# Rebuilding the preparation of an LSTM kernel: which engine makes the forms of Wx and the sums of Wh, and four steps from float32

## The diff under test

GpSimd keeps only its maxima over partitions. VectorE makes the forms of Wx, in halves: T1 and T3 between the loads, T2 and T4 later. ScalarE takes a sum of absolute values of each chunk of Wh in place of VectorE's maximum. The largest value of Wx is shared as soon as it is there. Four steps instead of two take their part of x from the float32 x and Wx, so the seven products begin with the third pair of x (q = 2), and the last two forms and the last chunk of Wh are cut behind step 0. In the loop, one semaphore counts all seven ScalarE results of a step, one the three products of VectorE, and the four small operations of a block's scales are spread among the other work of the block's last step. ScalarE runs a small tanh first of all. `nth(q)` is q - 1 and `taken(q)` holds from q = 2 on.

```diff
-        W_ORDER = ((0, "B11"), (1, "B21"), (2, "B22"), (6, "T3"), (4, "T1"), (5, "T2"), (3, "T4"))
+        W_ORDER = ((0, "B11"), (1, "B21"), (4, "T1"), (5, "T2"), (6, "T3"), (2, "B22"), (3, "T4"))
+        W_PLACE = {k: place for place, (k, _) in enumerate(W_ORDER)}
         def half(tile, a):
...
-        w_form = (w_block(0, 0), w_block(1, 0), w_block(1, 1), w_block(1, 0), w_block(0, 1), t2, t3)
+        w_form = (w_block(0, 0), w_block(1, 0), w_block(1, 1), w_block(1, 0), t1, w_block(0, 1), t3)
...
-            pe.wait_ge(bias_placed, 2)
+            pe.wait_ge(bias_placed, TB)
             for ch in range(NCH):
                 pe.wait_ge(wx_loaded[ch], 16 * NJ)
                 raw = by_tile(wx_raw[:, ch])
-                for s in range(2):
+                for s in range(TB):
                     for j in range(NJ):
                         mm = add(Z[s][L * j:L * j + B, :], x0_T[:, ch, s, :], raw[:, j])
-            mm.then_inc(raw_done, 1)
...
+                if isinstance(q, int) and q == FIRST_PAIR:
+                    pe.wait_ge(wx_lo_cut, 2 * W_PLACE[k] + 2)
...
+                        if part == 0 and isinstance(t, int) and t == 1:
+                            pe.wait_ge(wh_lo_cut, ch + 1)
...
-            first_product(1, 1)
-            second_products(1, 1)
...
-                    if isinstance(t, int) and t == 1:
-                        pe.wait_ge(z1_scaled, 1)
-                        pe.wait_ge(wh_hi_cut, NCH)
-                        pe.wait_ge(wh_lo_cut, NCH)
                     if started(t):
-                        if s % 2 == 0:
-                            pe.wait_ge(c12_added, q)
+                        if isinstance(t, int) and t < TB:
+                            pe.wait_ge(z_scaled, t)
+                        if s % 2 == 0 and taken(q):
+                            pe.wait_ge(c12_added, nth(q))
...
-            def step(t, n, s):
+            def gates(t, s):
                 scale = 1.0 if isinstance(t, int) and t == 0 else z_unscale
-                sc.wait_ge(z_done, t + 1)
...
+            def tanh_of_c(t):
                 for a in range(2):
                     sc.wait_ge(c_done, 2 * t + 1 + a)
-                    nc.scalar.activation(half(tanh_c, a), gc[:, a, 1], ACT.Tanh).then_inc(tanh_c_done, 1)
+                    nc.scalar.activation(half(tanh_c, a), gc[:, a, 1], ACT.Tanh).then_inc(gates_done, 1)
+            sc.wait_ge(c_cleared, 1)
+            nc.scalar.activation(tanh_c[:, 0:1], gc[:, 0, 1, 0:1], ACT.Tanh)
             sum_of_x(0, 0, 1)
             sum_of_x(1, 1, 1)
             sc.wait_ge(bias_loaded, 16 * NJ)
             sc.wait_ge(banks_opened, 8)
-            for s in range(2):
+            for s in range(TB):
                 nc.scalar.activation(Z[s][:, :], bias_bc[:, :], ACT.Copy).then_inc(bias_placed, 1)
...
-            for k, name in W_ORDER:
-                cut_wx_hi(k, {"T1": t1_made, "T2": t2_made, "T3": t3_made, "T4": t4_made}.get(name))
+            def sum_of_wh(ch):
+                sc.wait_ge(wh_loaded[ch], 16 * NJ)
+                nc.scalar.activation(wh_lo[:, ch], wh_raw[:, ch], ACT.Abs, accum_out=wmax4[:, 1, ch:ch + 1]).then_inc(wh_summed, 1)
+            def scale_raw(s):
+                sc.wait_ge(raw_done, NCH)
+                sc.wait_ge(scales_done, 1)
+                nc.scalar.activation(Z[s][:, :], Z[s][:, :], ACT.Copy, scale=z_scale(0)).then_inc(z_scaled, 1)
+            for ch in range(NCH):
+                cut_wx_hi(ch)
+                sum_of_wh(ch)
+            cut_wx_hi(4)
             sc.wait_ge(w_scale_done, 2)
-            scale_x(0, 0)
             cut_wh_hi(0)
-            cut_x_hi(1, 0, 0, 1)
-            set_run(1, 1, 0)
-            set_extra(1, 1, 0)
+            scale_x(1, 1)
+            scale_raw(1)
             cut_wh_hi(1)
-            sc.wait_ge(raw_done, 1)
-            nc.scalar.activation(Z[1][:, :], Z[1][:, :], ACT.Copy, scale=z_scale(0)).then_inc(z1_scaled, 1)
-            scale_x(1, 1)
-            set_c11(1, 1)
-            cut_wh_hi(2)
-            cut_wh_hi(3)
-            sum_of_x(2, 0, 2)
             cut_x_hi(2, 1, 1, 0)
-            set_c12(1, 1)
             set_run(2, 0, 1)
             set_extra(2, 0, 1)
+            sc.wait_ge(z_done, 1)
+            gates(0, 0)
+            cut_wh_hi(2)
+            tanh_of_c(0)
+            cut_wh_hi(3)
+            scale_raw(2)
+            scale_raw(3)
             set_z_unscale(0, 0)
+            cut_wx_hi(5)
+            cut_wx_hi(6)
+            sum_of_x(2, 0, 2)
             def block(i, n, r):
                 for s in range(TB):
-                    step(n * TB + s, n, s)
+                    if not isinstance(n, int) or n * TB + s > 0:
+                        sc.wait_ge(z_done, n * TB + s + 1)
+                        gates(n * TB + s, s)
+                        tanh_of_c(n * TB + s)
...
+            def largest_wx(ch):
+                v.wait_ge(wx_loaded[ch], 16 * NJ)
+                nc.vector.tensor_reduce(wmax4[:, 0, ch:ch + 1], wx_raw[:, ch], AX.X, ALU.max,
+                                        apply_absolute_value=True).then_inc(wmax4_done, 1)
+            def largest_weight(k):
+                v.wait_ge((wmax4_done, wh_summed)[k], NCH)
+                nc.vector.tensor_reduce(wmax[:, k:k + 1], wmax4[:, k], AX.X, ALU.max).then_inc(wmax_done, 1)
             def weight_scale(k):
...
+            def make_t1(cp):
+                v.wait_ge(wx_loaded[cp], 16 * NJ)
+                nc.vector.tensor_tensor(t1[:, cp], w_block(0, 1)[:, cp], w_block(0, 0)[:, cp], ALU.subtract).then_inc(t1_made, 1)
+            def make_t3(cp):
+                v.wait_ge(wx_loaded[2 + cp], 16 * NJ)
+                nc.vector.tensor_tensor(t3[:, cp], w_block(1, 1)[:, cp], w_block(0, 1)[:, cp], ALU.subtract).then_inc(t3_made, 1)
+            def make_t2(cp):
+                v.wait_ge(raw_done, cp + 1)
+                v.wait_ge(t1_made, cp + 1)
+                v.wait_ge(t3_made, cp + 1)
+                nc.vector.tensor_tensor(w_block(0, 1)[:, cp], t3[:, cp], w_block(0, 0)[:, cp], ALU.add).then_inc(t2_made, 1)
+            def make_t4(cp):
+                v.wait_ge(raw_done, 2 + cp + 1)
+                v.wait_ge(t2_made, cp + 1)
+                v.wait_ge(wx_lo_cut, 2 * W_PLACE[1] + cp + 1)
+                nc.vector.tensor_tensor(w_block(1, 0)[:, cp], w_block(1, 0)[:, cp], w_block(0, 1)[:, cp],
+                                        ALU.subtract).then_inc(t4_made, 1)
+            def cut_wx_lo(place):
...
             def prepare():
                 nc.vector.memset(gc[:, :, 1], 0.0).then_inc(c_cleared, 1)
+                constant_tables()
                 turn_x(0, 0, 1)
                 v.wait_ge(bias_loaded, 16 * NJ)
                 nc.vector.tensor_tensor(bias_d[:, :], bias_bc[:, HW:], bias_bc[:, 0:HW], ALU.subtract).then_inc(bias_d_done, 1)
                 turn_x(1, 1, 1)
-                weight_scale(0)
+                for ch in range(NCH):
+                    largest_wx(ch)
+                    if ch < 2:
+                        make_t1(ch)
+                    if ch == 2:
+                        make_t3(0)
+                largest_weight(0)
+                make_t3(1)
                 v.wait_ge(h0_loaded, 16 * NJ)
                 nc.vector.transpose(h0_T[:, :, :], h0_in[:, :].rearrange("p (ch l) -> p ch l", ch=NCH)).then_inc(h0_turned, 1)
-                for place, (k, _) in enumerate(W_ORDER):
-                    cut_wx_lo(k, place)
+                weight_scale(0)
+                make_t2(0)
+                make_t2(1)
+                cut_wx_lo(0)
+                cut_wx_lo(1)
+                make_t4(0)
+                make_t4(1)
+                cut_wx_lo(2)
+                cut_wx_lo(3)
+                largest_weight(1)
+                cut_wx_lo(4)
                 weight_scale(1)
                 scale_tables()
                 scale_block(0, 0)
                 scale_block(1, 1)
                 set_h_scale(0, 0)
-                first_forms(0, 0)
-                last_forms(0, 0)
                 cut_wh_lo(0)
-                cut_x_lo(1, 0, 1)
-                cut_wh_lo(1)
                 first_forms(1, 1)
                 last_forms(1, 1)
-                cut_wh_lo(2)
-                cut_wh_lo(3)
+                cut_wh_lo(1)
+                cut_x_lo(2, 1, 0)
+            def prepare_on():
+                cut_wx_lo(5)
+                cut_wx_lo(6)
                 turn_x(2, 0, 2)
-                cut_x_lo(2, 1, 0)
                 scale_block(2, 0)
...
             def last_products(t):
-                v.wait_ge(sig_done, 2 * t + 2)
-                v.wait_ge(tanh_g_done, 2 * t + 2)
+                v.wait_ge(gates_done, 7 * t + 4)
                 nc.vector.tensor_tensor(igfc[:, 1], half_gates(act, 1)[:, 0:2], gc[:, 1], ALU.mult).then_inc(igfc_done, 1)
             def last_c(t):
-                v.wait_ge(igfc_done, t + 1)
+                v.wait_ge(igfc_done, 3 * t + 3)
```

(162 more changed lines are left out.)

71 lines of the change are left out of this document (31 added, 40 removed).

## The computation

```python
def step(carry, xw_t):            # xw = einsum('ntd,dg->ntg', x, Wx) + b
    prev_h, prev_c = carry
    a = xw_t + prev_h @ Wh
    i = sigmoid(a[:, :Hd]); f = sigmoid(a[:, Hd:2 * Hd]); o = sigmoid(a[:, 2 * Hd:3 * Hd])
    g = tanh(a[:, 3 * Hd:])
    next_c = f * prev_c + i * g
    next_h = o * tanh(next_c)
    return ((next_h, next_c), next_h)
```

## Where the time went without the edit

| | |
|---|---|
| time, median of 3 runs | 2627.61 us (2627.37 to 2628.85) |
| the profiled execution's own time, and its span | 2627.08 us, 2625.3 us |
| PE busy | 2534.0 us, 97% of the span |
| DVE busy | 2176.8 us, 83% |
| ACT busy | 1528.8 us, 58% |
| POOL busy | 72.4 us, 3% |
| PEclk in the first two of 40 slices, then | 7 tenths, then 9 or more |
| mean granted clock of TensorE | 0.987 |

### Its profile

How to read it: one execution, slowest core, us unless ns; L and a number is a source line. 1 busy time by engine, 2 the same in 40 slices (tenths; PEclk the granted TensorE clock), 3 DMA queues, 4 the chain that set the end, 5 groups by cost and what they waited for, 6 DMA issues and landing times.

```text
span 2625.3 us, 164755 instructions
## 1 busy us (share of the span) xinstructions
PE 2534.0 (97%) x67528; PEld 1769.6 (67%) x67528; DVE 2176.8 (83%) x8771; ACT 1528.8 (58%) x5776; POOL 72.4 (3%) x138
## 2 busy tenths in 40 slices
PE   3599999999999999999999999999999999999998
PEld 0377677677667667667667667667667667667675
DVE  3888888888888888888888888888888888888886
ACT  2555655655655655655655655655655655655654
POOL 3000000000000000000000000000000000000000
PEclk7799999999999999999999999999999999999999
DMA  7011111111111111111111111111111111111111
GB/s 153 18 39 46 36 38 46 36 38 46 36 37 47 36 37 47 36 37 47 36 37 47 36 37 47 36 37 47 36 37 47 36 36 48 36 36 48 36 36 26
DMA packets 223519, 109.87 MB, mean 42 GB/s; under 512 B 25216, under 2 KB 222464, under 8 KB 222464
## 3 DMA queue, kind: packets, MB, share of 16 engines
q1 hardware_dynamic: 223488, 109.48, 16.7%
HBM read 75.83 MB, written 33.55 MB: 42 GB/s over the span
## 4 chain that ended last, share of the span: by engine, by line
PE 68%; DVE 20%; issue 4%; ACT 4%; DVEq 1%; ACTq 0%
PE Z L321 53%; PE run L321 12%; PE extra L321 4%; DVE h_hi L742 3%; ACT tanh_c L512 3%; DVE h_lo L786 2%; DVE gc L760 2%; DVE igfc L755 2%; DVE hT_hi L747 2%; DVE x_lo L622 1%; DVE y L796 1%; DVE gc L770 1%; DVE igfc L753 1%; DVE h L784 1%; DVE Z L628 1%
## 5 line engine op out<-in xcount | busy, mean ns | idle before, releaser
L321 PE MATMUL Z<-wh_hi,hT_hi 128*32 128x512 f16 x8176 | 797.0, 380 | 13.9 <-DVE hT_hi L747 5.6
L321 PE MATMUL Z<-wh_lo,hT_hi 128*32 128x512 f16 x8176 | 795.6, 379 | 0.0
L503 ACT ACTIVATE act<-Z 128x128 f32<-128x128 f32 x1024 | 287.2, 281 | 558.4 <-PE Z L321 558.4
L321 PE MATMUL Z<-wh_hi,hT_lo 128*32 128x512 f16 x8176 | 529.8, 379 | 0.0
L512 ACT ACTIVATE tanh_c<-gc 128x64 f32<-128x64 f32 x1024 | 262.4, 256 | 407.2 <-DVE gc L770 284.5
L321 PE MATMUL run<-wx_hi,x_hi 128*32 128x256 f16 x6120 | 433.5, 273 | 42.9 <-DVE x_lo L622 39.9
L321 PE MATMUL run<-wx_hi,x_lo 128*32 128x256 f16 x6120 | 433.6, 273 | 0.0
L321 PE MATMUL run<-wx_lo,x_hi 128*32 128x256 f16 x6120 | 433.6, 273 | 0.0
L321 PE MATMUL Z<-wx_hi,x_hi 128*32 128x256 f16 x6120 | 433.1, 273 | 0.0
L321 PE MATMUL Z<-wx_lo,x_hi 128*32 128x256 f16 x6120 | 433.0, 273 | 0.0
L321 PE MATMUL Z<-wx_hi,x_lo 128*32 128x256 f16 x6120 | 433.0, 273 | 0.0
(11 more groups left out here) (89 smaller groups left out, 4050.9 us busy)
## 6 DMA issues: line engine op xcount, KB each, us to landing
x_in<-in_x SPq DMA_DIRECT2D x512, 64.0 KB, 2.1
x_res<-in_x SPq DMA_DIRECT2D x512, 64.0 KB, 2.1
out_y<-y SPq DMA_DIRECT2D x512, 64.0 KB, 1.7
wx_raw<-in_Wx SPq DMA_DIRECT2D x16, 256.0 KB, 9.3
wh_raw<-in_Wh SPq DMA_DIRECT2D x16, 256.0 KB, 19.9
bias_bc<-in_bias SPq DMA_DIRECT2D x4, 64.0 KB, 2.1
h_in<-in_h SPq DMA_DIRECT2D x4, 16.0 KB, 14.1
```

What stands on the lines that cost most here:

```text
L321: return nc.tensor.matmul(out, lhsT, rhs, start=False, stop=last, skip_group_check=True)
L503: nc.scalar.activation(half_gates(act, a)[:, 0:2], half_gates(Z[s], a)[:, 0:2], ACT.Sigmoid, scale=scale).then_inc(sig_done, 1)
```

## On the chip

Change in run time: -1.8%.

The changed kernel takes 2581.71 us (median of 4 runs, 2580.12 to 2581.76) against 2628.23 us of the kernel before in the same comparison. The ratio is 0.9821, with a 95% interval of 0.9804 to 0.9838: 46.5 us less. The forecast was 2603 us, range 2596 to 2611, so about 21 us of the gain had not been forecast.

What follows compares the result with a forecast made beforehand. The prediction took TensorE to bound the running loop and VectorE to set the order before it. It summed 2627.6 - 25 (earlier start) + 1 (low clock) - 1 (loop edits) to about 2603 us, range 2596 to 2611.

Steps and rivals of the forecast that it cites:

- When the loop starts: Preparation: scale of Wh ready near 56 us instead of 84 us, step 2 near 85 us, 25 us earlier.
- two times two halves of a form: VectorE's T2 and T4 in the preparation: four halves estimated at 1.2 us each, together 5 us.
- a form cut at 2.73 us: VectorE in the preparation, after the scale of Wx: five forms cut at 2.73 us each, 14 us.
- the 8.85 us of maxima of Wh: Preparation: this work leaves VectorE, part of the scale of Wh coming 28 us sooner.
- A low clock at the start: TensorE starting again in the earlier loop start: a low clock costs perhaps 1 us.
- The scale of Wx 12 us earlier: Preparation: GpSimd delivered the maximum of Wx only at 44.4 us; the change brings its scale to about 33.5 us.
- Spreading the scale operations and joining waits can therefore give back at most about 9 us: Loop: TensorE busy 1494.72 of 1500 us, so both edits give at most about 9 us; 1 us counted.
- The forecast's way to no gain: Each block's last step: spread scales delay h by 0.2 us in 126 blocks, 25 us back, 2628 us; within 0.2% 0.03.

## Afterwards

### Why the prediction was wrong by nearly half the gain

The main cause of the measured 46.5 us is two independent things. The rebuilt preparation lets step 2 start at 83.5 us and not at 109.7 us: 26 us. With it alone the kernel took 2601.89 us. Either of the two small edits in the loop, alone, takes away a pause of TensorE, 0.31 us, that came once in every two blocks: 20 us. With both loop edits alone, on the old preparation, the kernel took 2606.86 us. The direction was forecast, and the first part at 25 us; the second was put at 1 us.

- **When the loop starts: right.** The prediction had the scale of Wx at 33.5 us, the scale of Wh near 56 us and step 2 near 85 us. The trace has 33.0, 54.0 and 83.5 us. The sizes held: two times two halves of a form 4.7 us (forecast 5, though twice the 0.69 us that it was taken from would have been 5.5), a form cut at 2.73 us, and the 8.85 us of maxima of Wh, which with VectorE doing them again cost 6.0 us at the end (2587.72 us). What the forecast said less clearly: until 50.8 us the changed kernel's chain runs through the load of the last chunk of Wh, which is there at 47.7 us, and through ScalarE, and only then through VectorE, which had about 2 us of room before. A low clock at the start was put at 1 us: TensorE's granted clock was 0.50, its lower level of 1.2 GHz, from 42 to 82 us, while it was busy for 12.4 of the 40 us, and 1.00 from 84 us on, after it had been busy without a break since 80.45 us. The 60 matmuls ahead of step 2 took 3.03 us there and take 1.65 us at the full clock: 1.4 us, which is in the 26 us.
- **The scale of Wx 12 us earlier: right in time, but not what pays by itself.** With only GpSimd's share moved ahead in the kernel before, the scale came at 32 us and the kernel took 2624.23 us, 3.6 us less than before. The other 23 us or so of the start come from the rest of the rebuilt preparation. Of its parts only one was undone alone, the sums of Wh on ScalarE (6.0 us); what the forms on VectorE and the work put behind step 0 bring each is not shown.
- **"Spreading the scale operations and joining waits can therefore give back at most about 9 us": wrong, they gave 20 us.** This is the step that failed, and with it the 1 us that the sum had for the loop. The step took the 1494.72 us of busy in 1500 us as a bound on what TensorE could still gain. A block took 19.69 us, and TensorE's work in it takes 19.53 us. 1500 us hold 76.2 blocks of 19.69 us, so the busy time was 19.62 us a block: of the 0.16 us lost in each, only 0.07 us was idle time and 0.09 us counted as busy, because records of matmuls overlap and a late start of up to 0.17 us (0.28 less 0.11) leaves no gap between them. The number of matmuls in the same window, 40574 against 40204, shows the loss that the busy time hides.
- **The chain of waits had said so.** On the page before, 20% of the chain that ended last ran through VectorE and only 68% through TensorE; a loop that TensorE bounds alone shows what the page after shows, 96%. The kernels with one of the two loop edits undone show 96% too, and with both undone it is 69% again. The share says that the loop hangs on VectorE, not by how much: here by 0.8% of the time. The waits of the weight loads (PEld) were there to be read as well, but only the longest tell: those for the high part of h reached 0.4 us before and 0.2 us with the separate waits put back, which lost no time in the loop, while the 61 us of waits for the low part were the same in both.
- **How the two edits work.** VectorE had no time in hand in the last two steps of a block, and behind the jump of its loop it started 0.66 us after ScalarE had begun the gates, where elsewhere it starts after 0.31 to 0.36 us. TensorE then lost 0.31 us. The joined waits bring the first half of c forward (0.39 us after the first product in place of 0.46 us) and the first high part of h (0.94 in place of 1.08 us), so each step is 0.14 us shorter; the spread takes about 0.24 us from the last step (1.35 us from the end of the last transposition of h to the end of the scales, in place of 1.59 us). With the scale operations put back together VectorE started 0.50 us after the gates behind the jump, still late, and TensorE lost nothing (2582.02 us). With the separate waits put back it started after 0.31 us, on time, and again nothing was lost in the loop (2582.75 us); that is more than the 0.24 us explain, and the rest was not traced. With both put back it was 0.67 us and the pause was there again (2601.89 us).
- **The jump costs the pause.** VectorE's loop body holds two blocks, and the kernel before pauses 59 times, once for each jump back, the last time at 2468.26 us. The last three bodies are written out without a jump. At the start of the first two of them VectorE has the same work behind it, starts 0.31 us after the gates, and TensorE does not pause. In the changed kernel the jump, with its 0.26 us of issue, falls into time in which VectorE would wait anyway. A longer loop body, which would thin the pauses out, was not tried.
- **The forecast's way to no gain did not happen.** It was that the spread scale operations delay h by 0.2 us in each block. The first one, ahead of the add of x, takes 0.12 us and lies in VectorE's spare time; no block got longer.

### What to carry to other kernels

A matmul engine that is "97% busy" may still be late: compare the time of one loop iteration with its matmuls at their steady pace, and look at the longest waits of the weight loads and at the share of the chain that other engines hold, before bounding what a small edit in the loop can give. Where a pause comes once per loop body, compare with the steps that are written out beside the loop. Where the loop sits on the edge between two engines, several small edits can each be worth the whole stall, so their gains don't add up and no one of them should be credited alone. In a preparation, work moved off a slow engine pays when the engine that takes it has waits for loads to fill; GpSimd and VectorE side by side gained little here, as each held the other up.

### What the runs showed of the hardware

- **GpSimd and VectorE side by side ran nearly one after the other.** With GpSimd's share of the largest Wx moved ahead of its forms, the cut of T3 on VectorE took 14.45 us for four operations beside three forms on GpSimd, and 2.73 us elsewhere in the same trace. It goes the other way too. There GpSimd's T3 ran beside VectorE's cuts for 3.0 us and took 7.36 us in place of 4.5 us. In the kernel before, T2 ran beside them for 7.9 us (51.99 to 59.91 us) and took 12.27 us: its loss (2.9 and 7.8 us against 4.5 us for the same form) is nearly the whole overlap. The Trainium skill, "SBUF — State Buffer", section "SBUF: two separate sides", says that the two engines share a pair of ports, and that, where the VectorE operation has two SBUF inputs (as these cuts have) and the GpSimd operation reads SBUF, whichever starts first holds the pair for the whole instruction while the other is blocked; the trace fits that, as the four slow cuts (46.90 to 61.35 us) end only when GpSimd's forms do (60.14 us), and the next four are at full speed; which engine held the ports when, it doesn't show.
- **GpSimd stood idle for 6 to 7 us where it changed between its maximum over partitions and a plain operation.** The gaps were 6.22 us and 7.20 us in the kernel before and 6.83 us with the share moved ahead, all with no wait that the profile shows. In the changed kernel, with maxima alone on it, the shares of the largest weights came 0.1 us after their input. Why the change costs this is not shown.
- **The early tanh did not spare the table of the gates.** The changed kernel runs a small tanh first of all, and still loads a table at 61.35 us, on the chain into step 0:

```profile
0.73 1.28 ACT L522 ACT_TABLE_LOAD   x1 [0.73 <-PEq L954]
...
61.35 1.28 ACT L507 ACT_TABLE_LOAD   x1
```

The kernel before had the same two loads of 1.28 us, the second at 99.68 us. Why the second stays is open: the gates begin with a sigmoid and the early operation is a tanh, and abs and copies lie between the two. An early sigmoid was not tried.
